# Variance of the channels by column chunks of the spectrum, with the sums on TensorE

**Profile.** One profiled execution on the slowest core, in us unless ns is written; L12 is line 12 of the kernel. 1 busy time (PEld: TensorE's weight loads), 2 busy tenths in 40 slices (PEclk: granted clock), 3 DMA queues, 4 the chain that ended last, 5 costly groups with the idle time before them and its releaser, 6 DMA issues.

```text
span 3535.0 us, 230090 instructions
## 1 busy us (share of the span) xinstructions
PE 2898.4 (82%) x98565; PEld 2038.3 (58%) x98565; DVE 2541.8 (72%) x4358; ACT 1146.3 (32%) x2860; POOL 1116.4 (32%) x1434
## 2 busy tenths in 40 slices
PE   6888888888886342366499999999999999999998
PEld 3555555555554332122377777777777777777776
DVE  4777777777776335755477777777777777777777
ACT  1222222222221221000144444444444444444444
POOL 4666666666665112455111111111111111111111
PEclk8999999999998555799799999999999999999999
DMA  7999999999999761699388888888888888888887
GB/s 229 330 322 331 327 330 323 326 326 327 333 327 274 93 92 19 205 349 352 118 302 302 302 300 301 301 302 300 301 302 301 302 303 300 301 302 302 300 300 279
DMA packets 630257, 1001.81 MB, mean 283 GB/s; under 512 B 103712, under 2 KB 464176, under 8 KB 630192
## 3 DMA queue, kind: packets, MB, share of 16 engines
q1 hardware_dynamic: 528816, 912.44, 78.5%
q10 hardware_dynamic: 101376, 88.39, 8.7%
HBM read 639.40 MB, written 361.28 MB: 283 GB/s over the span
## 4 chain that ended last, share of the span: by engine, by line
PE 50%; issue 15%; ACT 14%; ACTq 10%; DMA 6%; DVE 5%; SPq 0%; DVEq 0%; POOL 0%; POOLq 0%
PE bank L593 15%; ACT reg L645 13%; PE bank L584 11%; ACTq L653 6%; PE bank L421 6%; DMA reg<-xh_d 5%; PE bank L432 5%; PE bank L440 4%; PE bank L454 3%; PE bank L564 2%; PE bank L501 2%; PE bank L525 1%; ACT xh L645 1%; DVE reg L866 1%; PE bank L463 1%
## 5 line engine op out<-in xcount | busy, mean ns | idle before, releaser
L645 ACT ACTIVATE reg<-bank 128x512 f32<-128x512 f32 (+3 forms) x1696 | 844.7, 529 | 1105.7 <-PE bank L593 941.1
L1064 DVE STREAM_TRANSPOSE reg<-bank 128x256 f32<-128x256 f32 x2048 | 738.8, 418 | 335.5 <-PE bank L610 335.5
L768 POOL TENSOR_TENSOR reg<-reg 128x512 f32<-128x512 f32 x512 | 685.9, 1340 | 433.8 <-PE bank L432 402.0
L1068 DVE SCALAR_TENSOR_TENSOR reg<-reg,m,mwhit 128x1024 f32<-128x1024 f32 x512 | 657.8, 1285 | 72.1 <-DVE reg L1064 38.2
L593 PE MATMUL bank<-tab,reg 64*128 64x256 f32 x4096 | 692.5, 404 | 0.0
L822 POOL TENSOR_TENSOR reg<-reg,tab 128x64 f32<-128x64 f32 x512 | 164.2, 321 | 1550.1 <-ACT reg L645 828.0
L854 DVE TENSOR_TENSOR reg<-reg 128x512 f32<-128x512 f32 x512 | 526.5, 1028 | 36.6 <-DVE gmask L872 20.2
L610 PE MATMUL bank<-reg 32*32 32x128 f32 x32768 | 547.0, 279 | 1.7 <-DVE reg L1064 1.7
L610 PEld LDWEIGHTS bank<-reg 32*32 32x32 f32 x32768 | 370.5, 103 | 210.3 <-issue 171.5
L584 PE MATMUL bank<-tab,reg 64*128 64x64 f32 x8704 | 443.5, 235 | 46.2 <-ACT reg L645 46.1
L593 PEld LDWEIGHTS bank<-tab,reg 64*128 64x128 f32 x4096 | 458.5, 187 | 28.0 <-issue 0.7
(11 more groups left out here) (121 smaller groups left out, 1765.2 us busy)
## 6 DMA issues: line engine op xcount, KB each, us to landing
reg<-in_x_dram SPq DMA_DIRECT2D x256, 1024.0 KB, 8.2
reg<-in_x_dram SPq DMA_DIRECT2D x512, 512.0 KB, 3.9
out_dram<-reg SPq DMA_DIRECT2D x512, 512.0 KB, 2.9
xh_d<-xh ACTq DMA_DIRECT2D x128, 512.0 KB
reg<-xh_d SPq DMA_DIRECT2D x128, 512.0 KB, 5.9
gram_d<-gram ACTq DMA_DIRECT2D x64, 256.0 KB
reg<-gram_d SPq DMA_DIRECT2D x64, 256.0 KB, 4.8
spec_d<-psu ACTq DMA_DIRECT2D x512, 8.5 KB
```

The source lines that it names most:

```text
L645: copy = lambda o, i, **k: nc.scalar.activation(o, i, ACT.Copy, **k)
L768: nc.gpsimd.tensor_tensor(out=halves[:, q % 2, 1], in0=x_in[:, 2 * q:2 * q + 2, 0], in1=x_in[:, 2 * q:2 * q + 2, 1], op=ALU.subtract).then ...
L1064: ins = v.transpose(o_sb[:, q].rearrange("p n (f w) -> p f n w", f=2)[:, :, :, BL * j:BL * j + BL], bank[4 + j][:, 0:W].rearrange("p (f n ...
L1068: v.scalar_tensor_tensor(out=o_sb[:, q], in0=o_sb[:, q], scalar=m1[:, ds(t * 4 + q, 1)], in1=mwhit[:, :].unsqueeze(1).to_broadcast([P, 4, W]),
```

**Starting point.**

| | us |
|---|---|
| median of 3 runs (lowest, highest) | 3537.61 (3537.39, 3541.55) |
| profiled execution: its own time | 3536.93 |
| profiled execution: span | 3535.0 |
| variance stage in the span: first base to TensorE's sum | 1375.74 to 1438.34 |

**Reference program.**

```python
# layer 0
x = x + conv(gn(x), weight_re, weight_im, bias)   # rfft2, 32 x 17 modes, einsum, irfft2
# layer 1
x = x + whiten(gn(x))                             # covariance, Cholesky, inverse root

def gn(v, G=32, eps=1e-5):
    B_, C_, H_, W_ = v.shape
    g = v.reshape(B_, G, C_ // G, H_, W_)
    m = jnp.mean(g, axis=(2, 3, 4), keepdims=True)
    s = jnp.var(g, axis=(2, 3, 4), keepdims=True)
    return ((g - m) / jnp.sqrt(s + eps)).reshape(v.shape)
```

**Patch.** The products are cut by columns of the spectrum instead of by groups: nine chunks of four columns (the last has two) of all 512 groups. The two buffers now hold a chunk with the column as the outer dimension, so that VectorE and GpSimd go over it with an inner stride of 512 elements (2048 bytes), while `C` and `D` are read in runs of four neighbouring elements. VectorE makes every base; the product of the even chunks is made by GpSimd, that of the odd chunks by VectorE. TensorE sums each finished column over the partitions, into one of four strips of 32 rows of a PSUM bank; column 0 is weighted by a half in the matrix. At the end VectorE copies the bank to SBUF, and a product with ones adds the strips.

```diff
-BL = 32
+BL = 32
-            sgn=1, dcrow=1, pick=PAIRS, ones=P, mean=P)
+            sgn=1, dcrow=1, pick=PAIRS, ones=P, mean=P, halves=BL)
+    put("halves", np.full((P, BL), 0.5))
-        VN = min(64, NP // 2)
-        work, _ = cut(reg3, 0, 2, VN, KW)
+        work, _ = cut(reg3, 0, 2, 4, NP)
+        cuts = [(y, min(y + 4, KW)) for y in range(0, KW, 4)]
 # TensorE
+            for i, (y0, y1) in enumerate(cuts):
+                pe.wait_ge(*nth(("var_pool", "var_dve")[i % 2], i // 2 + 1))
+                for y in range(y0, y1):
+                    j = y % 4
+                    ins = mm(bank[1][BL * j:BL * j + BL, 0:NP], T("halves") if y == 0 else T("ones")[:, 0:BL],
+                             work[:, i % 2, y - y0], start=y < 4, stop=y >= KW - 4, skip_group_check=True)
+                ins.then_inc(S["var_part"], 1)
             pe.wait_ge(*nth("var_ready", 1))
-            mm(bank[1][:, 0:NP], T("ones"), tmp[:, :], **one).then_inc(S["var_mm"], 1)
+            mm(bank[0][:, 0:NP], T("ones"), tmp[:, :], **one).then_inc(S["var_mm"], 1)
 # GpSimd
-            for i in range(NP // VN):
-                pool.wait_ge(*nth("var_base", i + 1))
-                nc.gpsimd.tensor_tensor(out=work[:, i % 2], in0=work[:, i % 2], in1=C[:, VN * i:VN * i + VN],
-                                        op=ALU.mult).then_inc(S["var_prod"], 1)
+            for i in range(0, len(cuts), 2):
+                y0, y1 = cuts[i]
+                pool.wait_ge(*nth("var_base", i // 2 + 1))
+                part = work[:, 0, 0:y1 - y0].rearrange("p y n -> p n y")
+                nc.gpsimd.tensor_tensor(out=part, in0=part, in1=C[:, :, y0:y1], op=ALU.mult).then_inc(S["var_pool"], 1)
 # VectorE
-            def var_sum(i):
-                dve.wait_ge(*nth("var_prod", i + 1))
-                ch(v.tensor_reduce(out=tmp[:, VN * i:VN * i + VN], in_=work[:, i % 2], axis=AX.X, op=ALU.add))
-                ch(v.scalar_tensor_tensor(out=tmp[:, VN * i:VN * i + VN], in0=work[:, i % 2, :, 0], scalar=-0.5,
-                                          in1=tmp[:, VN * i:VN * i + VN], op0=ALU.mult, op1=ALU.add))
-
-            for i in range(NP // VN):
-                s = slice(VN * i, VN * i + VN)
-                ch(v.scalar_tensor_tensor(out=work[:, i % 2], in0=C[:, s], scalar=T("hk"), in1=D[:, s],
+            for i, (y0, y1) in enumerate(cuts):
+                if i >= 2:
+                    dve.wait_ge(*nth("var_part", i - 1))
+                part = work[:, i % 2, 0:y1 - y0].rearrange("p y n -> p n y")
+                ch(v.scalar_tensor_tensor(out=part, in0=C[:, :, y0:y1], scalar=T("hk"), in1=D[:, :, y0:y1],
                                           op0=ALU.mult, op1=ALU.add))
-                dve.sem_inc(S["var_base"], 1)
-                if i >= 1:
-                    var_sum(i - 1)
-            var_sum(NP // VN - 1)
+                if i % 2 == 0:
+                    dve.sem_inc(S["var_base"], 1)
+                else:
+                    v.tensor_tensor(out=part, in0=part, in1=C[:, :, y0:y1], op=ALU.mult).then_inc(S["var_dve"], 1)
+            dve.wait_ge(*nth("var_part", len(cuts)))
+            ch(v.tensor_copy(tmp[:, :], bank[1][:, 0:NP]))
             dve.sem_inc(S["var_ready"], 1)
             dve.wait_ge(*nth("var_mm", 1))
-            ch(v.scalar_tensor_tensor(out=r1[:, :], in0=bank[1][:, 0:NP], scalar=4.0 / AREA, in1=ssq[:, :],
+            ch(v.scalar_tensor_tensor(out=r1[:, :], in0=bank[0][:, 0:NP], scalar=4.0 / AREA / BL, in1=ssq[:, :],
                                       op0=ALU.mult, op1=ALU.add))
```

More of the change, by code:

```diff
@@ L244, in whiten_kernel @@
             modes_in_in0 modes_in_in1 weights_in0 weights_in1 weights_ready modes_ready mode_mm mode_act mode_dve conv_stored0 conv_stored1 conv_in
-            rot2_mm rot2_act c_ready m1_mm var_base var_prod var_ready var_mm r1_ready
+            rot2_mm rot2_act c_ready m1_mm var_base var_pool var_dve var_part var_ready var_mm r1_ready
             crs_in00 crs_in01 crs_in10 crs_in11 gram_in0 gram_in1 cr_ready q_half q_mm q_read gram_used
```

**Forecast.** The variance stage was taken as bound by one serial chain of VectorE and GpSimd, 62.6 us. Bases 20, VectorE's products 16, GpSimd's 27, gaps 2 and tail 3 made 68 us, 5 us longer: 3543 us, range 3529 to 3556.

**Outcome.** The kernel now needs 0.63% more time.

| | us |
|---|---|
| before, median of 7 runs | 3537.39 |
| changed, median of 7 runs (lowest, highest) | 3558.43 (3549.14, 3569.14) |
| ratio to before, 95% interval | 1.0063 (1.0046 to 1.0080) |
| variance stage before, first base to TensorE's sum | 62.6 |
| variance stage after | 77.2 |

The kernel became slower by about 21 us (16 to 28 by the interval). The profiled execution was the longest of the seven (3569.14 us), so single operations and the stage are read from it, and the whole from the median.

The account below looks back on a forecast made before the run.

Parts of the forecast that it names:

- a change within 0.2%: Whole kernel: the forecast's middle case, time within 0.2% of before, chance 0.45, beside slower 0.41 and faster 0.14.
- a strided write alone is free: Variance stage, VectorE's nine bases: writing the strided buffer adds nothing, eight at 2.34 us and one at 1.25, 20 us.
- the gaps: Variance stage: idle time between operations of the VectorE and GpSimd chain, put at 2 us.
- VectorE's and GpSimd's products: Variance stage: VectorE's four at 4.1 us each with strided reads, 16 us; GpSimd's five, an estimated third more, 27 us.
- The lock: Variance stage: VectorE and GpSimd do not overlap, before or after the change, so only the sum of their work counts.
- TensorE's tail: End of the variance stage: TensorE's last strip products and the copy out of PSUM, 3 us; other strips hidden.
- The rival: Variance stage: long strides cost nothing, products 2.3 us on VectorE, 4.5 on GpSimd; stage 54 us, kernel 3529; faster 0.14.

**Why the prediction was wrong.**

The prediction was that the stage would become 5 us longer and the kernel take 3543 us, within 3529 to 3556. The direction of the forecast time was right, though the largest chance (0.45) stood on a change within 0.2%; the size was not: 3558.43 us, 21 us more than before.

**The main cause.** The two product buffers were laid out with the column outside, so that VectorE and GpSimd write them with a stride of 2048 bytes. With this stride alone undone, in the otherwise same kernel, a base (`C * hk + D`, which VectorE makes) of 2048 elements fell from 3.75 to 2.35 us, VectorE's product from 3.67 to 2.29 us, GpSimd's from 6.09 to 4.55 us, the stage from 77.2 to 52.8 us, and the kernel's ratio to before from 1.0063 to 1.0003, about 21 us. Contiguous reads of the spectra `C` and `D`, with the stride kept, left VectorE's operations at 3.73 and 3.65 us. Of the kernel's 21 us, 14.6 us are the longer stage; the rest is about as much as the 32 columns that the change adds to its table of constants cost by themselves (below).

**The step that failed: a strided write alone is free.** It rested on one row, a memset over 512 elements, one in every 136 bytes, in 0.485 us. The bases read their inputs in runs and only write with a stride, and they took 31.6 us where the prediction had 20 us. 11.6 us of error in one term are more than the 9.2 us by which the stage was missed (77.2 against 68 us); the other terms together gave 2.4 us back, most of it in the gaps (0.4 us for 2) and VectorE's products. The memset has no input and another stride, so it was no row of the operation in question; the nearer row, a strided VectorE operation of 512 elements with 1.134 us against 0.693 us contiguous, read and wrote with a stride, and the prediction put its whole surplus down to the read. The bases show that the write alone costs: (3.75 - 2.35) us / 2048 = 0.68 ns per element, most of that row's 0.86 ns. A product, which also reads with that stride, pays no more on top: (3.67 - 2.29) us / 2048 = 0.67 ns. What a strided read alone costs no run shows.

**VectorE's and GpSimd's products: right in size, in part by luck.** Forecast were 16 and 27 us, measured 14.7 and 27.7 us. The prediction charged VectorE's products for a strided read; what they pay is what the bases pay for the strided write alone. That GpSimd would lose a third to the strides was a guess with no row behind it; 4.55 to 6.09 us is 34%. Not all of it is the buffer's: with the spectra read contiguously and the stride kept it took 5.52 us.

**The lock: right.** The prediction said that VectorE and GpSimd do not overlap here, so only the sum counts. The second base took 9.67 us after the change, 6.06 us of them until GpSimd's product ended. With all products on VectorE the stage went down from 77.2 to 66.15 us, though VectorE then did all the work: GpSimd's 27.7 us went and 16.6 us came, 11.1 us in all. The Trainium skill says the same on its page "SBUF — State Buffer", section "SBUF: two separate sides": the port pair that both share is an exclusive lock, held for the whole instruction, and a VectorE operation with two SBUF inputs needs it against a GpSimd operation that reads SBUF. The trace agrees: before the change a reduction with one input ran beside GpSimd in 2.42 us, as long as without it, while an operation with two inputs waited, the correction of 64 elements behind that reduction too, 2.39 us where the last one, with GpSimd idle, took 0.27 us:

```profile
1385.54 4.77 POOL L788 TENSOR_TENSOR reg<-reg 128x2176 f32<-128x2176 f32 x1 [2.42 <-DVEq L981]
1385.55 2.42 DVE L973 TENSOR_REDUCE tmp<-reg 128x64 f32<-128x2176 f32 x1
1388.00 2.39 DVE L974 SCALAR_TENSOR_TENSOR tmp<-reg,tmp 128x64 f32<-128x64 f32 x1
...
1435.49 2.42 DVE L973 TENSOR_REDUCE tmp<-reg 128x64 f32<-128x2176 f32 x1
```

**TensorE's tail: right.** 3 us were forecast, from the end of the last product to the sum it was 2.8 us; the strips of the other chunks were hidden.

**What the prediction had no term for: the wider table.** The change adds 32 columns to the table of constants, 128 bytes per partition, in front of all other buffers. The kernel before with these columns and nothing else ran at a ratio of 1.0021 (1.0010 to 1.0031), about 7 us. The accounts close with it within their intervals: 14.6 + 7 us against the 21 us measured; with all products on VectorE 3.6 + 7 us against 10.5 us; with the unstrided buffer -9.8 + 7 = -3 us against a ratio of 1.0003 (0.9988 to 1.0017), which is -4 to 6 us. Which transfer or stage pays for it, and why, stays open. In those runs the mean granted clock was 0.941, against 0.943 in the runs of the kernel before; whether the lower clock is the cause or goes with the longer time is not shown. No run has the unstrided buffer without the wider table.

**The rival.** The prediction's other side was that the strides cost nothing, with a stage of 54 us. That is the kernel with the unstrided buffer: 52.8 us. The change without its layout, with the sums on TensorE and half of the products on VectorE, is worth 9.8 us in the stage; the layout turned it into a loss of 14.6 us.

**What to carry to other kernels.**

When a change turns a buffer for one engine's sake, cost every operation of the other engines on it from a row with the same operands and the same strides; TensorE read columns with a stride of 16 bytes almost for free here (2.00 against 1.93 us a chunk, at a granted clock of 0.50, which is 1.2 GHz), so in such a stage it, and not VectorE, is the engine to give the stride to. Where two engines exclude each other, add their work up, and give it to the one that does it in less time (here a product took VectorE 3.67 us and GpSimd 6.09 us). And before costing a stage, see what else the diff moves: a wider table in front of all buffers cost about half as much as the longer stage did.

**What the runs showed of the hardware.**

- On VectorE a two-input operation of 2048 float32 elements took 2.35 us with a contiguous output and 3.75 us with an output stride of 2048 bytes; reads in runs of four elements (16 bytes) out of rows of 136 bytes cost next to nothing (3.75 us with them, 3.73 us without). The Trainium skill, "SBUF — State Buffer", in the note on cachelines in section "Door 1: The DMA port swizzle", has lines of 16 bytes and wants at least two hits in each for full bandwidth. The two-input operations fit it: 136 bytes are eight and a half such lines, so every other row begins 8 bytes off a line and its runs have two elements in each of two lines; they were free, and single elements were not. The memset does not fit it: with single elements, one in every 136 bytes, it took 0.485 us for 512, which is what the contiguous memsets of 290 and 1024 elements (0.300 and 0.912 us) give for that length. Whether that is its stride of 136 bytes or its lack of an input was not tried.
- On GpSimd the product of 2048 elements took 4.55 us with the buffer unstrided, 5.52 us with the buffer strided and the spectrum contiguous, and 6.09 us with both as changed: its reads in runs of four cost 0.57 us beside a strided buffer and nothing beside an unstrided one.
- A table wider by 128 bytes per partition, in front of all buffers, cost 0.21% (0.10 to 0.31) of the kernel; the reason was not found.
- Four matrix products with 32 output rows each, in four strips of one PSUM bank, took 1.93 us together, at a granted clock of 0.50 (1.2 GHz); one product with 128 output rows over the same 512 columns took 2.08 us at the same clock.
